# The second half of a selective scan on 8 cores: sums over states turned to tokens, and nine inputs scaled on ScalarE

**Trace summary.** The page is one execution under the profiler, slowest core; times in us unless marked ns, Lnnn a source line. Parts: engine busy times, 40 slices in busy tenths (PEclk is TensorE's granted clock), DMA queues, the critical chain, the costliest instruction groups (busy, mean ns, idle before and its releaser), DMA issues. The chain is left out here.

```text
span 214.9 us, 3764 instructions; the slowest of 8 cores (211.9 to 214.9 us)
## 1 busy us (share of the span) xinstructions
PE 191.0 (89%) x1279; PEld 131.9 (61%) x1279; DVE 163.0 (76%) x397; ACT 120.5 (56%) x243; POOL 102.1 (48%) x141
## 2 busy tenths in 40 slices
PE   6897899999989789796989988989988997997982
PEld 6785677666646433342566557548878996864641
DVE  2255998688899999998898877899998394277452
ACT  2377799999599995620234544678512351225240
POOL 7244468776976898455295522130894002012101
PEclk9999999999999999999999999999999998899999
DMA  7896696540331303000000000000111111000000
GB/s 100 258 287 230 92 313 161 161 114 6 98 82 25 88 3 98 2 0 0 0 0 3 2 0 5 0 0 0 21 19 18 21 19 15 0 3 2 0 24 24
DMA packets 14525, 12.32 MB, mean 57 GB/s; under 512 B 10406, under 2 KB 11818, under 8 KB 14506
## 3 DMA queue, kind: packets, MB, share of 16 engines
q1 hardware_dynamic: 14506, 12.08, 22.1%
HBM read 11.25 MB, written 0.29 MB: 54 GB/s over the span
## 5 line engine op out<-in xcount | busy, mean ns | idle before, releaser
L935 POOL TENSOR_TENSOR shared_region<-shared_region,m_c_sb 128x512 f32<-128x512 f32 x31 | 39.4, 1274 | 13.7 <-DVE shared_region L1483 8.9
L1113 PE MATMUL m_yps<-shared_region,ident 128*128 128x512 f32 x64 | 32.8, 597 | 1.0 <-DVE shared_region L1502 0.6
L1304 ACT ACTIVATE shared_region<-m_delta,m_a_neg 128x256 f32<-128x256 f32 x64 | 27.9, 497 | 3.6 <-DVE shared_region L1483 2.3
L532 ACT ACTIVATE f_s<-m_front,scale_back 128x512 f32<-128x512 f32 x12 | 8.1, 686 | 18.6 <-PE m_front L483 18.6
L664 DVE SCALAR_TENSOR_TENSOR f_acc<-f_s,f_gate,f_acc 128x256 f32<-128x256 f32 x30 | 14.8, 493 | 2.5 <-ACT f_s L532 1.5
L1483 DVE TENSOR_TENSOR_SCAN shared_region<-shared_region,m_carry,m_Bps 128x256 f32<-128x256 f32 x22 | 15.4, 735 | 0.8
L1113 PEld LDWEIGHTS m_yps<-shared_region,ident 128*128 128x128 f32 x64 | 11.3, 191 | 6.8 <-POOL shared_region L935 2.6
L1483 DVE TENSOR_TENSOR_SCAN shared_region<-shared_region,m_Bps 128x256 f32<-128x256 f32 x22 | 13.7, 670 | 0.8 <-issue 0.3
L480 PE MATMUL m_front<-f_parts,f_zh 128*128 128x512 f16 x48 | 14.3, 378 | 0.0
L1973 POOL TENSOR_TENSOR s_rr<-s_ms,shared_region 128x1 f32<-128x1 f32 x2 | 1.1, 538 | 26.3 <-DVE s_ms L2639 26.3
L431 POOL TENSOR_TENSOR f_rr<-f_ss,f_half 128x1 f32<-128x1 f32 x6 | 3.6, 597 | 18.7 <-ACT f_sq L550 18.7
(11 more groups left out here) (426 smaller groups left out, 516.5 us busy)
## 6 DMA issues: line engine op xcount, KB each, us to landing
m_c_sb<-m_c_rows SPq DMA_DIRECT2D x8, 512.0 KB, 5.0
split_whole<-in_L_ffn_expert_w SPq DMA_DIRECT2D x4, 512.0 KB, 9.8
s_w_in<-in_L_attn_b_W_in SPq DMA_DIRECT2D x2, 656.0 KB, 10.2
m_w_conv<-in_L_attn_a_conv_w SPq DMA_DIRECT2D x2, 512.0 KB, 7.4
x_res<-in_L_attn_a_x SPq DMA_DIRECT2D x2, 256.0 KB, 6.0
m_w_in<-in_L_attn_a_in_proj_w SPq DMA_DIRECT2D x2, 256.0 KB, 8.7
s_w_out<-in_L_attn_b_W_out SPq DMA_DIRECT2D x1, 512.0 KB, 10.4
m_w_out<-in_L_attn_a_out_proj_w SPq DMA_DIRECT2D x1, 256.0 KB, 9.9
```

The source lines that it names most:

```text
L532: nc.scalar.activation(self.s[:, q, EB * j:EB * (j + 1), :].rearrange("p e n -> p (e n)"), self.h_bank(unit), ACT.Silu, scale=self.scale.b ...
L935: nc.gpsimd.tensor_tensor(hc[:, step % NHC], hs[:, step % NHS], bc_mid(c_sb[:, quad % 2, n % NCQ, :], KD), ALU.mult).then_inc(s_hc, 1)
L1113: nc.tensor.matmul(yps[:].rearrange("p k t -> p (k t)"), ident[:], hc[:, step % NHC].rearrange("p k t -> p (k t)"), start=(n == 0), stop=( ...
L1304: ins = nc.scalar.activation(dA[:, step % NDA, m, :], delta[:, h, m, :], ACT.Exp, scale=a_neg[:, m, n:n + 1])
```

**Old kernel.**

- median of three runs: 215.34 us (215.28 to 215.83)
- the profiled execution: 216.65 us, span of its slowest core 214.9 us
- busy over the span: PE 89%, DVE 76%, ACT 56%, POOL 48%
- busy from 75 to 90 us: PE 12.48, DVE 14.55, ACT 11.37, POOL 11.76 of 15 us
- busy from 90 to 100 us: PE 8.96, DVE 9.37, ACT 2.06, POOL 5.92 of 10 us
- granted TensorE clock, 60 to 160 us: 1.00
- one unit of experts on PE (start 88.34, next work 89.86 us): 1.52 us
- one `accumulate` on PE (start 90.07, next work 90.93 us): 0.86 us
- four transposes of 128x128 on PE (L440): 0.63 us
- GpSimd's low part of a weight (L273): 2.12 us
- DVE's `f_z` (L571), during such a low part, and later: 1.24 us each, 0.41 us
- DVE's `f_equal` (L596), during such a low part, and later: 1.35 us, 0.40 us

**Reference program.**

```python
h = _rmsnorm(x, norm_w)
xc, z = jnp.split(h @ in_proj_w.T, 2, axis=-1)
xc = _silu(conv(xc, conv_w) + conv_b)
dBC = xc @ x_proj_w.T                      # delta (64), Bm (16), Cm (16)
delta = _softplus(delta @ dt_proj_w.T + dt_proj_b)
deltaA = jnp.exp(delta[..., None] * A)     # 16 states
BX = (delta * xc)[..., None] * Bm[:, :, None, :]
_, hs = jax.lax.associative_scan(_scan_combine, (deltaA, BX), axis=1)
y = jnp.einsum('blhn,bln->blh', hs, Cm) + D * xc
out = y * _silu(z) @ out_proj_w.T
```

**Modification.** The second half's sum over states is made with tokens on partitions: four transpositions of a step's result add in PSUM in place of one pass through the identity. z is projected by tokens too, the gated result is turned once more (`turn_g`, `take_g`) before the output projection, and `experts(1, 1)` and `experts(1, 2)` run before `out_proj(1)`. Nine steps in place of three get their u times B from ScalarE, by tokens (`scale_u`), and PE transposes them into the bank. The low parts of the weights are made at other steps, and three short groups of idle matmuls are put in (`fill`).

```diff
-    BY_PE = (8, 10, 12, 13, 14, 15, NS + 3, NS + 5, NS + 7)
+    BY_PE = (8, 10, 12, 13, 14, 15, NS + 3, NS + 5, NS + 7, NS + 9, NS + 11, NS + 12, NS + 13, NS + 14, NS + 15)
...
+                if n == 2:
+                    split.low(pool, 1)
                 if n == 3:
                     ffn.scales(pool, 0)
-                    split.low(pool, 1)
                 if n == 5:
                     split.low(pool, 2)
-                if n == 7:
+                if n == 6:
                     split.low(pool, 3)
...
+            def z_by_token(t):
+
+                pe.wait_ge(s_delta, KD)
+                pe.wait_ge(s_hT, 2 * KD)
+                pe.wait_ge(s_wz, 16)
+                for k in range(KD):
+                    mm = nc.tensor.matmul(bank_of(1, Z)[:, t * D:(t + 1) * D], hT_of[1][:, k, t * P:(t + 1) * P],
+                                          w_in[:, 1, k, :], start=(k == 0), stop=(k == KD - 1))
+                if t == TB - 1:
                     mm.then_inc(s_full, 1)
...
+                at = BY_PE.index(step)
                 for t in range(TB):
                     for k in range(KD):
-                        mm = nc.tensor.matmul(bank[:, k, t * P:(t + 1) * P], u_turned[h][:, t * D + k * P:t * D + (k + 1) * P],
-                                              b_diag[:, BY_PE.index(step) % 2, t, :], start=(t == 0 and k == 0),
-                                              stop=(t == TB - 1 and k == KD - 1), skip_group_check=True)
+                        if h == 0:
+                            mm = nc.tensor.matmul(bank[:, k, t * P:(t + 1) * P], u_turned[:, t * D + k * P:t * D + (k + 1) * P],
+                                                  b_diag[:, at % 2, t, :], start=(t == 0 and k == 0),
+                                                  stop=(t == TB - 1 and k == KD - 1), skip_group_check=True)
+                        else:
+                            mm = nc.tensor.transpose(bank[:, k, t * P:(t + 1) * P], scaled_u[at % 2][:, t, k * P:(k + 1) * P],
+                                                     ident[:])
                 mm.then_inc(s_B, 1)
...
-                nc.tensor.matmul(yps[:].rearrange("p k t -> p (k t)"), ident[:],
-                                 hc[:, step % NHC].rearrange("p k t -> p (k t)"), start=(n == 0),
-                                 stop=(n == NS - 1)).then_inc(s_hcu, 1)
+                if h == 0:
+                    mm = nc.tensor.matmul(yps[:].rearrange("p k t -> p (k t)"), ident[:],
+                                          hc[:, step % NHC].rearrange("p k t -> p (k t)"), start=(n == 0), stop=(n == NS - 1))
+                else:
+                    for t in range(TB):
+                        for k in range(KD):
+                            mm = nc.tensor.matmul(by_token[:, t, k * P:(k + 1) * P], hc[:, step % NHC, k, t * P:(t + 1) * P],
+                                                  ident[:], is_transpose=True, start=(n == 0 and t == 0 and k == 0),
+                                                  stop=(n == NS - 1), skip_group_check=True)
+                mm.then_inc(s_hcu, 1)
...
+            def turn_g():
+
+                pe.wait_ge(s_g, 2)
+                for k in range(KD):
+                    for t in range(TB):
+                        mm = nc.tensor.transpose(bank_of(1, GT)[:, k * TH + t * P:k * TH + (t + 1) * P],
+                                                 gated[:, t, k * P:(k + 1) * P], ident[:])
+                mm.then_inc(s_full, 1)
...
+            def fill():
+                keep_busy(nc, front[1][:, 0:P], ident, 3)
+
+            ffn_pieces = {2: lambda: out_proj(0), 3: lambda: fill(), 4: lambda: (accumulate_skip(1), fill()), 6: lambda: fill(),
...
             accumulate(2 * NS - 1)
+            experts(1, 1)
+            turn_g()
+            experts(1, 2)
             out_proj(1)
-            experts(1, 1)
-            experts(1, 2)
             experts(1, 3)
...
+            def scale_u(step):
+
+                n, at = step - NS, BY_PE.index(step)
+                act.wait_ge(s_full, full(1, UT))
+                act.wait_ge(s_inj, operand(B_TURNED, 1))
+                act.wait_ge(s_B, BY_PE[at - 2] + 1)
+                for t in range(TB):
+                    ins = nc.scalar.activation(scaled_u[at % 2][:, t, :], bank_of(1, UT)[:, t * D:(t + 1) * D], ACT.Copy,
+                                               scale=b_turned[:, 1, t, n:n + 1])
+                ins.then_inc(s_inj, 1)
...
+                      7: lambda: (scale_u(NS + 11), split.high_ssd(act, 1)), 8: lambda: scale_u(NS + 12),
+                      9: lambda: scale_u(NS + 13), 10: lambda: scale_u(NS + 14),
+                      11: lambda: (scale_u(NS + 15), tables.load(tables.SILU), ffn.silu(act, 0, 0), ffn.silu(act, 0, 1)),
```

More of the change, by code:

```diff
@@ L703, in phase_mamba_ffn @@
     NCQ = 4
-    HT, XC, CV, Z, DBC, DT, BT, UT = range(8)
+    HT, XC, CV, Z, DBC, DT, BT, UT, GT = range(9)
     WARM_UP = 12
-    BY_PE = (8, 10, 12, 13, 14, 15, NS + 3, NS + 5, NS + 7)
+    BY_PE = (8, 10, 12, 13, 14, 15, NS + 3, NS + 5, NS + 7, NS + 9, NS + 11, NS + 12, NS + 13, NS + 14, NS + 15)
     with ExitStack() as ctx:
@@ L784, in phase_mamba_ffn @@
         s_full = sem("front_full")
-        s_hT = sem("hT_ready")
+        s_hT = sem("hT_then_turned_g_ready")
         s_xc = [sem(f"xc{h}_ready") for h in range(2)]
@@ L823, in phase_mamba_ffn @@
         bias.whole = g[0:bias.E + 2]
-        u_turned = (g[:].rearrange("p k t -> p (k t)"), y2[:].rearrange("p k t -> p (k t)"))
+        u_turned = g[:].rearrange("p k t -> p (k t)")
         b_diag = hT[:].rearrange("p i (k t) -> p i k t", k=TB)
+        scaled_u = [tile[:].rearrange("p k t -> p (k t)").rearrange("p (t d) -> p t d", t=TB) for tile in (sp_in, hT)]
+        by_token = yps[:].rearrange("p k t -> p (k t)").rearrange("p (t d) -> p t d", t=TB)
+        gated = g[:].rearrange("p k t -> p (k t)").rearrange("p (t d) -> p t d", t=TB)
+        gT = hn[:].rearrange("p t d -> p (t d)").rearrange("p (k t) -> p k t", k=KD)
         def dve_injects(step):
@@ L834, in phase_mamba_ffn @@
         operands = [(B_TURNED, 0), (U_TURNED, 0), (DIAGONAL, 8), (DIAGONAL, 10), (DIAGONAL, 12), (DIAGONAL, 13), (DIAGONAL, 14),
-                    (B_TURNED, 1), (DIAGONAL, 15), (U_TURNED, 1)] + [(DIAGONAL, step) for step in BY_PE if step >= NS]
+                    (B_TURNED, 1), (DIAGONAL, 15)] + [(DIAGONAL, step) for step in BY_PE if step >= NS]
         def operand(kind, of):
@@ L843, in phase_mamba_ffn @@
                         CV: turn_bank[:], Z: front[1][:], DBC: front[0][:], DT: front[1][:],
-                        BT: spare[:], UT: spare[:]})
+                        BT: spare[:], UT: spare[:], GT: mix_bank[:]})
         halves = {(0, HT, 1): Bps[:, 0, 0], (0, XC, 1): yps[:, 0], (0, CV, 1): mix_bank[:, 0:TH]}
         order = [(0, HT, 0), (0, HT, 1), (0, XC, 0), (0, XC, 1), (0, CV, 0), (0, CV, 1), (1, HT), (0, DBC), (0, DT), (0, BT), (0, Z),
-                 (1, XC), (0, UT), (1, CV), (1, Z), (1, DBC), (1, BT), (1, DT), (1, UT)]
+                 (1, XC), (0, UT), (1, CV), (1, Z), (1, DBC), (1, BT), (1, DT), (1, UT), (1, GT)]
         def bank_of(h, use):
@@ L1006, in in_proj @@
             def in_proj(h, use, m, ks=range(KD)):
-                if use == Z and h == 1:
-                    pe.wait_ge(s_delta, KD)
                 if h == 0:
@@ L1121, in accumulate_skip @@
                 for k in range(KD):
-                    nc.tensor.matmul(yps[:, k, :], skip_diag[:, k, :], xs[:, h, k, :], start=False, stop=False,
-                                     skip_group_check=True)
-            out_bank = (front[0][:], Bps[:, 0].rearrange("p i t -> p (i t)"))
+                    if h == 0:
+                        nc.tensor.matmul(yps[:, k, :], skip_diag[:, k, :], xs[:, 0, k, :], start=False, stop=False,
+                                         skip_group_check=True)
+                    else:
+                        for t in range(TB):
+                            nc.tensor.matmul(by_token[:, t, k * P:(k + 1) * P], xs[:, 1, k, t * P:(t + 1) * P],
+                                             skip_diag[:, k, :], start=False, stop=False, skip_group_check=True)
+            out_bank = (front[0][:], Bps[:, 0].rearrange("p i t -> p (i t)"))
+            def turn_g():
[4 more added lines that the diff above has]
+                                                 gated[:, t, k * P:(k + 1) * P], ident[:])
+                mm.then_inc(s_full, 1)
             def out_proj(h):
-                pe.wait_ge(s_g, h + 1)
                 if h == 0:
+                    pe.wait_ge(s_g, 1)
                     pe.wait_ge(s_wo, 16)
@@ L1134, in out_proj @@
                     pe.wait_ge(s_scan, 2 * NS)
+                    pe.wait_ge(s_hT, 2 * KD + 1)
                 for t in range(TB):
                     for k in range(KD):
-                        mm = nc.tensor.matmul(out_bank[h][:, t * D:(t + 1) * D], g[:, k, t * P:(t + 1) * P],
```

(43 more changed lines are left out.)

**After the run.** Run time went up by 2.4%.

The changed kernel takes 221.48 us against 215.59 us of the kernel before (medians of four runs each), a ratio of 1.0245 with a 95% interval of 1.0161 to 1.0328. A run in which the cores of a die show a lower clock than the others is left out of every ratio, here one of 240.49 us. On another chip it took 219.55 us against 214.65 us, 1.0213 (1.0138 to 1.0288). It is slower, by 1.4 to 3.3% by the two intervals, where a gain of 1% was forecast.

The account below looks back on a forecast made before the run. The prediction took DVE to set the pace where the change acts, the scan's second half. Its terms, -3.5 - 0.5 + 2.0, gave about -2 us, perhaps a few tenths lost later: 213.3 us, range 211.0 to 215.8.

Parts of the forecast that it names:

- What removing six multiplications frees: Second half of the scan, on DVE: six fewer multiplications by u with hand-over, 0.77 us each, 4.6 us of a gapless path.
- That TensorE would wait for the silus and the last inputs behind it: End of the scan: earlier scan and later silus make PE wait, the last two steps' inputs behind two units of experts.
- about 2 us: End of the scan: the part of the gain lost to PE's wait for the silus and the inputs behind it.
- a scan that ends 3.5 us earlier: Second half of the scan: its end some 3.5 us earlier, after about 2 us of the gain is lost.
- its sentence on the other side: Scan: last four steps stall over 2.5 us, or PE's clock is lower; 216.5 us with longer tail; slower by over 0.3%: 0.14.
- +2.0 - 0.5: Scan's end to residual: residual about 2.2 us later after the sum, last sum 0.5 us shorter; entered as -0.5 + 2.0.
- a few tenths: Behind the residual: perhaps a few tenths of a us lost later, beside the sum of about -2 us.
- GpSimd's low parts made at other steps giving back up to 1 us: Where DVE makes `f_equal`: low parts no longer running beside it should give back up to 1 us more.

**Why the prediction was wrong.**

The main cause of the measured outcome: with the change TensorE has to wait 2.6 to 2.9 us for a silu near the end of the scan, its granted clock falls from 1.00 to 0.50 (2.4 to 1.2 GHz) on most cores, and the inputs of the scan's last two steps stand behind units of experts that now run at half speed; then two more units stand ahead of the output projection. With twelve idle matmuls put into the wait and the projection put back ahead of the units, the kernel took 214.76 us against 214.65 us before (ratio 1.001), where the changed kernel took 219.55 us on the same chip.

On the first chip the kernel was 5.9 us slower where 2 us less was forecast. By the medians over the cores, the second half of the scan took 0.7 us more, the way from it to the gate's end 0.1, from there to the residual 2.4, and what lies behind 2.6 us more. The last, on the other chip 0.2 us, goes with clock dips on single cores, and its cause stays open.

- **What removing six multiplications frees: right for a step, too high in all.** The forecast was 0.77 us a step, 4.6 us in all, from a pitch of 2.07 us with the multiplication and 1.30 us without. With the units of experts moved behind the last input the four last scans ran back to back (2.64 us for two steps), and the second half took 35.64 us against 38.64, 3.0 us less. The missing 1.6 us is mostly one wait of DVE, 1.25 us, for ScalarE's tanh behind the silus. The prediction did not see that wait.
- **That TensorE would wait for the silus and the last inputs behind it: right. Its price: mis-sized, and this is the step that failed.** The prediction put "about 2 us" on it, with units of 1.52 us at full clock. With the wait filled by idle matmuls the clock stayed full and DVE idled 2.0 us there, but only 0.76 us of it for the inputs and 1.25 us for the tanh, so that the sum would have come out right in part by luck. In the changed kernel DVE idled 5.1 us on the slowest core, 1.56 for the tanh and 3.5 us for the inputs, since a unit took 2.96 us and a whole step 3.4 us. The forecast of a scan that ends 3.5 us earlier turned into a second half that is 0.7 us longer. With the wait filled the same order gave 36.49 us, 2.15 us less than before, and the one core of the changed kernel that kept the full clock by itself took 36.48 us, so the clock alone takes 2.9 us of the second half. The prediction had the lower clock only in its sentence on the other side, as an alternative to the stalls and for 216.5 us in all; here it came behind a stall and multiplied its price.
- **What brought the lower clock: the wait.** Filling it kept the clock at 1.00 from 90 to 105 us on all eight cores, with nothing else changed. Matmuls of 512 columns start 0.215 us apart at the one level and 0.427 us at the other. "TensorE: Matmul & The Clock Gate" of the Trainium skill, in its part on the clock gate, has two states of the clock, 1.2 and 2.4 GHz, and idle time as what takes TensorE back to the lower one; the traces agree with both. But the length of the wait alone doesn't settle it: of 16 cores of the changed kernel, one kept 1.00 behind the same 2.58 us that brought others down, and with the projection put ahead of the units one of eight kept it behind 3.22 us.
- **The tail: "+2.0 - 0.5" was too kind by 1.0 us.** Gate to residual took 4.57 us in place of 2.16, 2.4 us more. The 0.5 us from a shorter last sum did not come: from the last scan to the gate's end it took 2.95 us in place of 2.86, because four sums had piled up behind a unit of experts and ran at the end in one go (1.91 us). With only three steps scaled, as before the change, nothing piled up, and the one core whose clock was still near full there (0.97) took 2.48 us, about 0.4 us less than before. With the projection put right behind the turned result, gate to residual took 3.56 us, so of the 2.4 us the order was 1.0 and the extra turn, with its copy, 1.4.
- **A price behind the tail that the prediction put at "a few tenths".** DVE came late with the next tiles, so TensorE waited 2.30 us for them. Behind that wait the clock dipped between 105 and 120 us on 4 of 16 cores of the changed kernel, on 6 of 8 with the scan's units of experts moved behind its inputs, on 7 of 8 with the idle matmuls in the wait, and on 1 of 8 with three steps scaled; with the projection put back ahead of the units there was no such wait, and none of 16 cores dipped. The shares differ too much to say what such a dip hangs on besides the wait.
- **GpSimd's low parts made at other steps giving back up to 1 us: wrong.** GpSimd's work met other instructions of DVE: the pair of normalisations took 1.27 us in place of 2.40, but a 2-column operation went from 0.17 to 1.15 us, and the comparison that had taken 1.35 us took 1.36 us, now beside GpSimd's products with C, which the low part had pushed there.
- **Not needed for a loss: the six scaled steps.** With three steps scaled, as many as before, and the rest of the change kept, the kernel took 219.22 us (ratio 1.0175): a second half of 38.4 us, a longer tail, and the clock fell at the scan's end, behind waits of 1.40 and 1.03 us.

What stays open: the transposed sums do the same work in half of TensorE's time (four in 0.44 us in place of 0.86), so TensorE has more gaps. Between 70 and 85 us, behind waits of 1.7 and 0.8 us (at most 1.0 us before), the clock dipped on 27 of the 56 cores of the changed kernel and its variants, and on none of 8 before. Where the clock was full afterwards these dips cost the second half up to 0.3 us, and 0.8 to 1.85 us where a slice of 5 us stood near 0.50. Whether turning matmuls into transpositions had a part of its own in that was not tried: no run takes the transposed sums alone out or puts them in alone.

**What to carry to other kernels.**

When a change frees the bounding engine, ask for each engine's wait what it does to the clock of TensorE behind it: a wait of 2.6 to 2.9 us cost 2.9 us more through the clock on most cores, and idle matmuls in it, which look like waste, bought that back. Put what the bound chain needs (here the last inputs and the projection) ahead of work that waits for another engine, and check on all cores: the time is that of the slowest, and the same program's stretch took 36.5 us on one core and 39.7 us on another.

**What the runs showed of the hardware.**

- The granted clock after a wait of 2.6 to 2.9 us differed by core in one execution: 1.00 through, or half speed for 3 to 6 us after it. The second half took 36.48, 38.1 or 39.2 to 39.7 us accordingly. The clock also fell near 89 us on three cores of the kernel with the units of experts behind the inputs, where no wait in the 15 us before was over 1.04 us.
- Four transpositions of 128x128 float32 that add in PSUM took 0.44 us from start to the next work at full clock and 0.85 us at half; one float32 pass of 512 columns through the identity took 0.86 us. The profile has the pass as two matmul instructions and each transposition as one.
- Two scaled copies of 128x256 from PSUM took ScalarE 0.83 us, against 0.68 us for two of 128x128 from the identity before.
- DVE's small operations stretched beside GpSimd's work on large tiles: 0.17 to 1.15 us (128x2), 0.14 to 0.63 us (128x8). "GPSIMD Engine Reference" of the Trainium skill, in its specifications, states that GpSimd's SBUF interfaces are shared with VectorE and that VectorE's instructions with two SBUF inputs, or in a mode that uses two ports, contend with it. The 128x8 operation has two inputs, and its row agrees; no run here shows which mode the 128x2 one ran in.
